# Turned weights in partition order, raw rows awaited three steps later, modes stored four samples at a time

## The chip, the cores and the metric

The kernel runs on one core of one Trainium2 chip. The metric is the device time of one execution in microseconds (us). The core has TensorE (PE, with PEld for its weight loads), VectorE (DVE), ScalarE (ACT), GpSimd (POOL) and SyncE (SP). In this kernel SP issues nearly all DMAs, in the order in which its program lists them, on one queue that all 16 DMA engines of the core serve.

## The reference

The input x has 16 samples of 32 channels and 256 x 256 pixels, in float32. There are two residual layers, and each adds to x what it computes from the group-normalised x.

```python
# layer 0: per sample, three 3x3 convolutions in a row; their weights are a softmax mix of 4 experts
x = x + _L0_conv_ref(_gn(x), w_c1, w_c2, weight1, weight2, weight3)
# layer 1: 2-D Hartley transform, 64 x 64 modes kept, channels mixed mode by mode, transformed back
x = x + _L1_conv_ref(_gn(x), weight, bias)
#   total = einsum('bixy,ioxy->boxy', x_even, kernel) + einsum('bixy,ioxy->boxy', x_odd, kernel_rev)
```

`weight` of layer 1 is a tensor (in, out, y, x) of 32 x 32 x 64 x 64. The mixing needs it with the in-channels on partitions and, for each mode, the out-channels side by side: (y, in, x, out). That transposition is called turning here.

## The kernel before

The program has four parts that follow one another, with a barrier between them.

**Convolutions** (`build_convs`, lines 62 to 692). A loop over the 16 samples; in it, 33 steps of two image rows for each of four row phases, so the 128 partitions hold 4 phases x 32 channels. In a step t TensorE makes three convolutions one behind the other (`conv`, line 352; matmuls at line 365), ACT and DVE split each result into two float16 parts (`hi` line 422, `lo` line 587), ACT copies the ring to a second ring with other rows (`copy_b`, lines 303 to 307), DVE adds the residual (`x1`, line 602) and POOL normalises the input (line 738). Beside this, DVE turns the weights of layer 1, four values of y in each sample. SP loads four raw rows, one for each y, into the 32-partition quarters of `w_rows` (line 233). DVE copies column 0 to column M behind the row (line 657), then turns `w_rows` into `w_cols[0]` in rising order (`turn_rising`, line 531, at step 5 of each of the 4 passes of the inner loop) and into `w_cols[1]` in falling order (`turn_falling`, line 536, at steps 27, 28, 30 and 31). SP stores both with one DMA each (line 274). The order of SP's work at the end of a sample is written out by hand: the last loads for the next sample, the two stores of turned weights, the four stores of the sample's last rows (line 279), and then, at the head of the next pass, the four raw rows of the next sample. DVE waits for them and for the stores of turned weights behind step 2 of that sample (lines 655 and 656):

```python
                step(n0, 2, ("C", 0, s, None))
                dve.wait_ge(turned_out, s * 32 + 1)
                dve.wait_ge(rows_here, s * 64 + 64)
                chain(nc.vector.tensor_copy(w_rows[:, :, M], w_rows[:, :, 0]), nb)
```

**Forward transform** (`build_forward`, line 855). Each sample is 8 groups of 4 channels, 1 MB each; SP loads them into four buffers `xt` (line 918). ACT and DVE split a group into `xh` and `xl` (lines 1135 and 1083), TensorE transforms along h and then along w, DVE takes the middle result (lines 1094 and 1096) and ACT writes the modes into `fs` (lines 1146 to 1148), one buffer for each half of a sample. SP stores a half with four DMAs of 128 KB (line 929), in pieces of 64 values (256 bytes). DVE fetches the scale of the next sample (line 1075) once in each sample. In sample 1 SP also loads the turned weights of the first two chunks of the next part (line 849).

**Mix** (`build_mix`, line 1183). 8 chunks of 4 pairs of mode rows, each in 4 steps of 16 matmuls (line 1264). A chunk needs 4 MB of turned weights (`wt`, two buffers; 16 DMAs of 32 partitions, line 849) and 2 MB of modes (`f_raw`, two buffers; 4 DMAs of 32 partitions, line 1222), and stores 1 MB (line 1228). The weights of chunk k are issued when the matmuls of chunk k - 2 are done (`made`). The modes of chunk k are issued when those of chunk k - 2 have been spread into `ft` (lines 1293 and 1304).

**Inverse transform** (`build_inverse`, line 1321). It reads x1 and the mixed modes and writes the output.

Of the kernel before, what the change touches and what calls it, by code (L numbers as in the profile page):

```python
# [22 lines left out]
P = 128  # L23
C = 32
# [4 lines left out]
Q = 4  # L29
CHUNK = 2  # L30
NCH = 33
# [30 lines left out]
def build_convs(nc, x, w_c1, w_c2, w1, w2, w3, mode_w, turned_d, consts, x1d, stats1_d, S):  # L62
# [4 lines left out]
    with ExitStack() as ctx:  # L67
# [103 lines left out]
        def _(sp):  # L171
# [56 lines left out]
            with sp.Fori(0, S) as s:  # L228
                nxt = sp.snap((s + 1) % S)
                n0 = sp.snap(s * NCH)  # L230
                sp.wait_ge(turned, s * 8 + 1)
                for j in range(4):
                    sp.dma_start(w_rows[j * C:(j + 1) * C, :, 0:M], mode_w[:, :, bass.ds(s * 4 + j, 1), :].rearrange("i o a x -> i o (a x)")
                                 ).then_inc(rows_here, 16)
                with sp.Fori(0, 3) as i:
                    ni = sp.snap(n0 + i * 6)
                    for k, buf in ((0, "A"), (1, "B")):
                        g = 1 + k

                        sp.wait_ge(x1_ready, ni + (3 * g + 1) + 1)  # L240
                        store_out(buf, s, i * 12 + (6 * g - 4))

                        sp.wait_ge(lo_ready[0], ni + (3 * g + 3) + 1)
                        load_x(buf, s, i * 12 + 6 * (g + 2), 6)
                        load_res(buf, s, i * 12 + (6 * (g + 2) - 4))
                        sp.wait_ge(stat_read, s * 8 + i * 2 + (k + 1))
                        load_stat(buf, nxt, i * 2 + (g + 1))
                for g, buf in ((7, "A"), (8, "B")):
                    sp.wait_ge(x1_ready, n0 + (3 * g + 1) + 1)
                    store_out(buf, s, 6 * g - 4)  # L250
                    sp.wait_ge(lo_ready[0], n0 + (3 * g + 3) + 1)
                    load_x(buf, s, 6 * (g + 2), 6 if g == 7 else 4)
                    load_res(buf, s, 6 * (g + 2) - 4)
                    if g == 7:

                        for q in range(Q):
                            b, n = edge(q)[0]
                            sp.dma_start(shifted(x1s, s, q, b, n), out["C"][q * C:(q + 1) * C, b:b + n, :]).then_inc(stored["C"], 16)
                        for q in range(Q):
                            b, n = edge(q)[1]  # L260
                            sp.dma_start(res["D"][q * C:(q + 1) * C, b:b + n, :], shifted(xs, s, q, 62 + b, n)).then_inc(res_here["D"], 16)
                        load_c(nxt)
                nxt2 = sp.snap((s + 2) % S)
                sp.wait_ge(stat_read, s * 8 + 8)
                sp.sem_inc(passed, 1)
                for g, buf, done in ((1, "A", 9), (2, "B", 10)):
                    sp.wait_ge(x1_ready, n0 + (3 * done + 1) + 1)
                    store_out(buf, s, 6 * done - 4)
                    load_x(buf, nxt, 6 * g, 6)
                    load_res(buf, nxt, 6 * g - 4)  # L270
                    load_stat(buf, nxt2, g - 1)
                sp.wait_ge(turned, s * 8 + 9)
# [3 lines left out]
                sp.wait_ge(x1_ready, n0 + NCH + 1)  # L276
                for q in range(Q):
                    b, n = edge(q)[1]
                    sp.dma_start(shifted(x1s, s, q, 62 + b, n), out["D"][q * C:(q + 1) * C, b:b + n, :]).then_inc(stored["D"], 16)
# [11 lines left out]
            sp.wait_ge(turned_out, 32 * S + 1)  # L291
# [171 lines left out]
        def _(dve):  # L463
# [185 lines left out]
            with dve.Fori(0, S) as s:  # L649
# [5 lines left out]
                dve.wait_ge(turned_out, s * 32 + 1)  # L655
                dve.wait_ge(rows_here, s * 64 + 64)
                chain(nc.vector.tensor_copy(w_rows[:, :, M], w_rows[:, :, 0]), nb)
                dve.sem_inc(passed, 1)
                with dve.Fori(0, 4) as i:
                    ni = dve.snap(n0 + i * 6)  # L660
                    for t in range(3, 9):
# [10 lines left out]
                        if t == 5:  # L672
                            turn_rising(i)
# [3 lines left out]
                for t in range(27, NCH + 2):  # L677
# [121 lines left out]
M = 64  # L799
# [35 lines left out]
ROWS = 4  # L835
# [5 lines left out]
def load_weights(engine, turned_d, k, part, half, wt, here):  # L841
# [10 lines left out]
W_DMAS = 16 * ROWS * 4  # L852


def build_forward(nc, x1d, stats_d, spec, f_d, fm_d, turned_d, wt, S):
# [7 lines left out]
    NX = 4  # L863
    with ExitStack() as ctx:
# [29 lines left out]
        fs = [sb(f"fs{i}", [P, 2, 4, P]) for i in range(2)]  # L894
# [15 lines left out]
        fv = f_d.rearrange("m t (g c) r s x -> m t s c r g x", c=4)  # L910

        @block.sync
        def _(sp):
# [11 lines left out]
            def store(half, s, last_n):  # L925
# [7 lines left out]
            def sample(s, before, n):  # L933
                for g in range(8):
                    sp.wait_ge(lo_ready, 2 * n + (2 * (8 + g - NX) + 2))
                    load(s, g)
                    if isinstance(s, int):
                        some_weights(g)
                    if g == 4:
                        store(0, before, n + 3)  # L940
                    if g == 7:
                        store(1, before, n + 7)

            def some_weights(g):
                load_weights(sp, turned_d, g // 4, g // 2 % 2, g % 2, wt[g // 4], w_here)

            sample(1, 0, 0)
            with sp.Fori(0, S - 2) as k:
                before = sp.snap(k + 1)
                sample(sp.snap(k + 2), before, sp.snap(before * 8))  # L950
            store(0, S - 1, (S - 1) * 8 + 3)
            store(1, S - 1, (S - 1) * 8 + 7)
            for b in range(NX):
                sp.wait_ge(x_here[b], 16 * 2 * S)
            for half in range(2):
                sp.wait_ge(f_out[half], 64 * S + 1)
            sp.wait_ge(mid_out, 16 * S + 1)
            sp.wait_ge(w_here, 2 * W_DMAS)
# [168 lines left out]
        def _(act):  # L1127
# [10 lines left out]
            def take_f(g, n, s):  # L1138
# [11 lines left out]
            def sample(s, even, last):  # L1150
# [6 lines left out]
                for g in range(9):  # L1157
# [4 lines left out]
                    if g:  # L1162
                        take_f(g - 1, n0 + (g - 1), s)
# [343 lines left out]
```

## Time and profile before

| | us |
|---|---|
| median of three runs | 4900.0 |
| the three runs | 4899.5, 4900.0, 4906.57 |
| the profiled execution | 4891.78 |
| its span, first to last instruction | 4890.0 |

In the profiled execution the four parts take from 0 to about 3452 us, to 3953 us, to 4192 us and to the end. A row of the timeline gives start, duration, engine, line, operation, output <- inputs, and in brackets how long the engine had been idle before and which instruction or transfer ended that. In a table of stretches "PEclk" is the clock granted to TensorE (1.00 is 2.4 GHz, 0.50 is 1.2 GHz), and "DMA share" the mean busy share of the 16 DMA engines, which may pass 1 where packets overlap.

### The profile page before, as it was taken

The page shows a single profiled execution, that of the slowest core. Times are in us where ns is not written, and L with a number is a line of the kernel's source. Part 1 is how long each engine was busy: PE and PEld are TensorE (multiplying, and loading weights), DVE is VectorE, ACT ScalarE, POOL GpSimd, SP SyncE. Part 2 cuts the span into 40 slices and gives each one's busy share as a digit, 9 for nine tenths or more (in the row PEclk, how much of TensorE's full clock was granted, in tenths as well). Part 3 has the DMA queues.
Part 4 walks back from the last instruction along what each step waited for, and adds up shares of the span by engine and source line. Part 5 has one row for each costly group of instructions (what it writes and reads, how often), then busy time and mean ns, then how long its engine had stood idle before and what let it go on. Part 6 is the DMA issues. An engine that isn't in the chain of part 4 may idle for free. (4 is left out here: it accounts for less than half of the span.)

```text
span 4890.0 us, 121018 instructions
## 1 busy us (share of the span) xinstructions
PE 4345.1 (89%) x40114; PEld 2691.7 (55%) x40114; DVE 2848.9 (58%) x4570; ACT 3288.5 (67%) x6225; POOL 1676.3 (34%) x1955
## 2 busy tenths in 40 slices
PE   5989989899998989989899998989578865899998
PEld 2545445444444545444444444544467765788887
DVE  4656556565555656555565555656589953465555
ACT  3878778777777877778787877877478863333333
POOL 3455454545545454454545545454100000000000
PEclk9999999999999999999999999999799987999999
DMA  5867777677766867676676776867899999899999
GB/s 146 194 162 179 175 183 171 163 183 171 187 167 164 195 159 186 169 188 167 162 188 168 181 175 161 196 160 179 247 336 350 348 225 233 312 407 403 407 407 379
DMA packets 710886, 1092.24 MB, mean 223 GB/s; under 512 B 184400, under 2 KB 582512, under 8 KB 650608
## 3 DMA queue, kind: packets, MB, share of 16 engines
q1 hardware_dynamic: 710000, 1090.82, 79.9%
q14 instruction: 95, 0.78, 0.1%
q8 instruction: 23, 0.38, 0.0%
q10 hardware_dynamic: 768, 0.26, 0.0%
HBM read 763.44 MB, written 327.43 MB: 223 GB/s over the span
## 5 line engine op out<-in xcount | busy, mean ns | idle before, releaser
L365 PE MATMUL bank<-ring_B,w_now 128*64 128x512 f16 (+1 forms) x14283 | 3117.8, 379 | 199.2 <-ACT ring_B L307 153.4
L365 PE MATMUL bank<-ring_A,w_now 128*64 128x512 f16 (+1 forms) x14283 | 3118.0, 379 | 0.0
L365 PEld LDWEIGHTS bank<-ring_B,w_now 128*64 128x64 f16 x14283 | 1550.9, 110 | 1576.6 <-ACT ring_B L307 148.9
L365 PEld LDWEIGHTS bank<-ring_A,w_now 128*64 128x64 f16 x14283 | 1553.8, 110 | 128.4 <-issue 1.9
L303 ACT COPY ring_B<-ring_A 64x516 f32<-64x516 f32 x1590 | 988.2, 622 | 713.7 <-DVE ring_A L598 640.1
L598 DVE SCALAR_TENSOR_TENSOR ring_A<-bank,ring_A 128x512 f16<-128x512 f32 (+1 forms) x1027 | 696.3, 678 | 1112.4 <-ACT ring_A L433 1100.1
L305 ACT COPY ring_B<-ring_A 64x516 f32<-64x516 f32 x1059 | 658.6, 622 | 12.3
L433 ACT ACTIVATE ring_A<-bank 128x512 f16<-128x512 f32 (+1 forms) x1027 | 597.7, 582 | 32.4 <-PE bank L365 27.6
L756 POOL TENSOR_TENSOR ring_A<-xn,ring_A 128x512 f16<-128x512 f32 x515 | 582.5, 1131 | 94.7 <-POOL xn L754 89.5
L1407 PE MATMUL i_ob<-i_back,i_u 128*128 128x256 f32 x2048 | 529.9, 382 | 9.1 <-ACT i_u L1433 4.7
L1462 DVE SCALAR_TENSOR_TENSOR i_ot<-i_ob,i_bias_bc,i_xt 128x512 f32<-128x512 f32 x512 | 365.0, 747 | 290.4 <-DMA i_xt<-x 148.8
L1433 ACT COPY i_u<-i_ub 128x256 f32<-128x256 f32 x512 | 189.9, 372 | 439.1 <-PE i_ub L1392 439.0
L753 POOL TENSOR_SCALAR ring_A<-x_in_B,norm_now 128x512 f16<-128x512 f32 x224 | 172.8, 771 | 835.9 <-DMA x_in_B<-in_x 451.8
L1407 PEld LDWEIGHTS i_ob<-i_back,i_u 128*128 128x128 f32 x2048 | 388.6, 191 | 70.6 <-ACT i_u L1433 15.3
L753 POOL TENSOR_SCALAR ring_A<-x_in_A,norm_now 128x512 f16<-128x512 f32 x240 | 185.1, 771 | 642.0 <-DMA x_in_A<-in_x 427.9
L1083 DVE SCALAR_TENSOR_TENSOR f_xl<-f_xt,f_scale_now,f_xh 128x1024 f16<-128x1024 f32 x256 | 316.4, 1277 | 65.9 <-ACT f_xh L1135 63.9
L1135 ACT ACTIVATE f_xh<-f_xt,f_scale_now 128x1024 f16<-128x1024 f32 x256 | 278.6, 1145 | 109.6 <-DMA f_xt<-x 72.6
L1392 PE MATMUL i_ub<-i_back,i_t 128*128 128x256 f32 x1026 | 306.9, 381 | 12.2 <-ACT i_t L1439 12.2
L991 PE MATMUL f_b<-f_cst,f_y 128*128 128x130 f32 x1024 | 160.4, 304 | 101.1 <-DVE f_y L1096 96.1
L1264 PE MATMUL m_bank<-m_wt,m_ft 128*128 128x128 f32 x1024 | 138.0, 305 | 98.4 <-DMA m_wt<-turned 63.8
L980 PE MATMUL f_b<-f_wave,f_xh 128*128 128x65 f16 x2048 | 217.0, 200 | 7.4 <-issue 7.4
L306 ACT COPY ring_B<-ring_A 64x258 f32<-64x258 f32 x531 | 216.1, 407 | 6.2
(160 smaller groups left out, 4536.2 us busy)
## 6 DMA issues: line engine op xcount, KB each, us to landing
f_xt<-x SPq DMA_DIRECT2D x128, 1024.0 KB, 7.1
i_xt<-x SPq DMA_DIRECT2D x128, 1024.0 KB, 16.0
out<-i_ot SPq DMA_DIRECT2D x128, 1024.0 KB, 14.2
st_in_A<-in_x SPq DMA_DIRECT2D x65, 1024.0 KB, 7.4
st_in_B<-in_x SPq DMA_DIRECT2D x65, 1024.0 KB, 7.7
x_in_A<-in_x SPq DMA_DIRECT2D x324, 192.0 KB, 3.9
res_A<-in_x SPq DMA_DIRECT2D x324, 192.0 KB, 5.1
res_B<-in_x SPq DMA_DIRECT2D x324, 192.0 KB, 4.9
```

What stands on the lines that cost most here:

```text
L303: engine(v(b, 1, s0, 2), v(a, 0, s0, 2))
L305: return engine(v(b, 0, s0, 2), v(a, 1, s0 - 1, 2))
L365: last = nc.tensor.matmul(dst[64 * half:64 * half + 64, 0:nb * IMG], w_now[n][:, w, 64 * dx:64 * dx + 64], r[side][:, kind, s0:s0 + nb, dx ...
L433: last = nc.scalar.activation(dst, src[:, b * IMG:(b + k) * IMG].rearrange("p (b w) -> p b w", b=k), ACT.Copy, scale=sc)
L598: last = nc.vector.scalar_tensor_tensor(at(1), src[:, b * IMG:(b + k) * IMG].rearrange("p (b w) -> p b w", b=k), sc, at(0), ALU.mult, ALU. ...
L753: nc.gpsimd.tensor_scalar(hi, src, norm_now[:, 0:1], norm_now[:, 1:2], ALU.mult, ALU.add).then_inc(hi_ready[0], 1)
L756: nc.gpsimd.tensor_tensor(lo, xn[:], hi, ALU.subtract).then_inc(lo_ready[0], 1)
L1083: nc.vector.scalar_tensor_tensor(part(xl[g % NX]), part(xt[g % NX]), scale_now[even][:, ch:ch + 1], part(xh[g % NX]), ALU.mult, ALU.subtra ...
L1135: nc.scalar.activation(part(xh[g % NX]), part(xt[g % NX]), ACT.Copy, scale=scale_now[even][:, ch:ch + 1]).then_inc(hi_ready, 1)
L1392: nc.tensor.matmul(ub[c % 2][:, 0:IMG], t2[c // 16][:, c % 16, :], back_h, start=True, stop=True).then_inc(u_ps, 1)
L1407: last = nc.tensor.matmul(ob[c % 4][:, a * IMG:(a + 1) * IMG], u[c % 2][:, a * P:(a + 1) * P], back_w, start=True, stop=True)
L1462: nc.vector.scalar_tensor_tensor(ot[b][:, c % 4, :], ob[c % 4][:], bias_bc[:, c:c + 1], xt[b][:, c % 4, :], ALU.add, ALU.add).then_inc(o_r ...
```

## The change

- The scratch tensor `turned` becomes [M/2 row pairs, 2 parts, 2 halves, C, M * C], so that one row pair holds the 128 partitions of a step of the mix in their order. The four row DMAs of a chunk become 1 MB each on 128 partitions, in place of 16 of 256 KB on 32 (the first row pair still takes three).
- The two stores of turned weights in a sample become eight, one for each y and order, from 32 partitions each. The raw rows of the second eight samples are fetched in falling order of y, so SP's loop is written as two loops of eight passes.
- DVE waits for raw rows and stored weights ahead of `turn_rising`, at step 5 in place of step 2, in each of the 4 passes. The copy of column 0 to column M moves to step 27, ahead of the first `turn_falling`.
- `fs` holds four samples, and a half is stored once in four samples, in pieces of 1 KB; `modes` has its first two axes exchanged. A chunk's modes are then one DMA of 2 MB on 128 partitions, in place of four of 512 KB on 32 (chunk 0: one of 1.5 MB and four small ones).

```diff
@@ build_convs, SP: `for half in range(2)` round the loop over samples
-                    sp.dma_start(w_rows[j * C:(j + 1) * C, :, 0:M], mode_w[:, :, bass.ds(s * 4 + j, 1), :] ...
+                        y = sp.snap((s * -ROWS + (3 * M // 2 - j)) % (M // 2) + M // 2) if half else s * ROWS + j
+                        sp.dma_start(w_rows[j * C:(j + 1) * C, :, 0:M], mode_w[:, :, bass.ds(y, 1), :] ...
...
-                for i in range(2):
-                    sp.dma_start(turned_d[i, bass.ds(s * 4, 4)].rearrange("y i x -> (y i) x"), w_cols[i].rearrange("p x o -> p (x o)")
-                                 ).then_inc(turned_out, 16)
+                    r0 = sp.snap(s * ROWS - half * (M // 2)) if half else s * ROWS
+                    for i, at in ((0, half), (1, 1 - half)):
+                        for j in range(ROWS):
+                            sp.dma_start(turned_d[bass.ds(r0 + j, 1), i, at].rearrange("a i x -> (a i) x"),
+                                         w_cols[i][j * C:(j + 1) * C].rearrange("p x o -> p (x o)")).then_inc(turned_out, 16)
@@ build_convs, DVE
-                dve.wait_ge(turned_out, s * 32 + 1)
-                dve.wait_ge(rows_here, s * 64 + 64)
-                chain(nc.vector.tensor_copy(w_rows[:, :, M], w_rows[:, :, 0]), nb)
-                dve.sem_inc(passed, 1)
...
                         if t == 5:
+                            dve.wait_ge(turned_out, s * 128 + 1)
+                            dve.wait_ge(rows_here, s * 64 + 64)
                             turn_rising(i)
...
+                    if t == 27:
+                        chain(nc.vector.tensor_copy(w_rows[:, :, M], w_rows[:, :, 0]), nb)
@@ load_weights
-    p = slice((2 * part + half) * C, (2 * part + half + 1) * C)
-    for t in range(ROWS):
-        r = ROWS * k + t
-        y = (M - r if half != part else r) if r else M // 2 * half
-        engine.dma_start(wt[p, t, :], turned_d[part, y]).then_inc(here, 16)
+    rows = turned_d[ROWS * k + t]
+    if k or t:
+        engine.dma_start(wt[:, t, :], rows.rearrange("a h i x -> (a h i) x")).then_inc(here, 16)
+        return
...
@@ build_forward
-        fs = [sb(f"fs{i}", [P, 2, 4, P]) for i in range(2)]
+        fs = [sb(f"fs{i}", [P, 2, 2, 4, NS, M]) for i in range(2)]
...
-                        sp.dma_start(fv[m, part, s].rearrange("c r g x -> (c r) g x")[:, 4 * half:4 * half + 4, :],
-                                     fs[half][:, m, :, part * M:(part + 1) * M]).then_inc(f_out[half], 16)
+                        sp.dma_start(fv[m, part, q].rearrange("c r g x -> (c r) g x")[:, 4 * half:4 * half + 4, :],
+                                     fs[half][:, m, part].rearrange("p g s x -> p g (s x)")).then_inc(f_out[half], 16)
...
-                if k == 0:
-                    act.wait_ge(f_out[half], s * 64 + 1)
+                if k == 0 and e == 0:
+                    act.wait_ge(f_out[half], q * 64 + 1)
@@ build_mix
-                        sp.dma_start(f_raw[k % 2][p, own:T].rearrange("p t b x -> p (t b x)"),
-                                     f_d[g, part, :, T * k + own:T * k + T].rearrange("i r b x -> i (r b x)")).then_inc(f_here[k % 2], 16)
+                sp.dma_start(f_raw[k % 2][:, own:T].rearrange("p t b x -> p (t b x)"),
+                             f_d[:, :, :, T * k + own:T * k + T].rearrange("a h i r b x -> (a h i) (r b x)")).then_inc(f_here[k % 2], 16)
...
-                    for part in range(2):
-                        for half in range(2):
-                            load_weights(sp, turned_d, k, part, half, wt[k % 2], w_here[k % 2])
+                    for t in range(T):
+                        load_weights(sp, turned_d, k, t, wt[k % 2], w_here[k % 2])
```

## Rows read from the trace of the kernel before

**Rows 1.** Busy time by stretch, one row per part of the program, columns named first.
```profile
core 0: us, PE busy (x) PEld busy (x) DVE busy (x) ACT busy (x) POOL busy (x), PEclk, DMA share, GB/s
0.00:3452.00 3452.00, 3159.14 (x28776) 1618.58 (x28776) 1956.97 (x3211) 2587.74 (x4863) 1669.97 (x1945) 0.98 0.73 175
3452.00:3953.00 501.00, 375.13 (x7240) 352.53 (x7240) 412.61 (x683) 367.51 (x688) 5.82 (x2) 0.90 0.96 320
3953.00:4192.00 239.00, 137.96 (x1024) 135.85 (x1024) 82.39 (x96) 106.06 (x96) 0.48 (x8) 0.79 0.93 213
```

**Rows 2.** Waits over the whole span: engine, line, releaser: us in total, times, longest.
```profile
PE bank L365 <- ACT ring_B L307: 153.4, 33, 8.5
...
DVE first L657 <- DMA first<-in_L_conv_weight: 124.1, 15, 8.5
```

**Rows 3.** Timeline of DVE where one sample begins, and at its later step 5.
```profile
1349.78 0.42 DVE L616 BATCH_NORM_STATS2 bn<-out_C 32x6 f32<-32x256 f32 x1
1358.43 0.20 DVE L657 COPY first<-first 128x32 f32<-128x32 f32 x1 [8.23 <-DMA first<-in_L_conv_weight]
...
1377.00 0.61 DVE L531 COPY first<-first  x1
```

**Rows 4.** Timeline of PE at the same place.
```profile
1362.46 0.64 PE L365 MATMUL bank<-ring_B,w_now 128*64 128x512 f16 x1 [8.20 <-ACT ring_B L307]
```

**Rows 5.** Line 365 alone by stretch, behind that stall and behind an earlier one.
```profile
1362.46:1367.46 5.00, 5.00 (x24) 2.12 (x26) 0.50 0.00 0
1367.46:1372.46 5.00, 5.00 (x48) 2.52 (x46) 0.97 0.00 0
1153.38:1155.80 2.42, 2.42 (x14) 1.08 (x12) 0.50 0.00 0
```

**Rows 6.** Timeline of SP's DMA issues at the same place: turned weights, last rows, raw rows.
```profile
1338.05 0.91 SPq L274 DMA_DIRECT2D turned<-first  x2
1341.50 1.84 SPq L279 DMA_DIRECT2D x<-out_D  x4
1348.89 4.77 SPq L233 DMA_DIRECT2D first<-in_L_conv_weight  x4
```

**Rows 7.** Timeline of DVE behind step 27 of the sample before.
```profile
1301.35 0.69 DVE L598 SCALAR_TENSOR_TENSOR ring_A<-bank,ring_A 128x512 f16<-128x512 f32 x1 [1.56 <-ACT ring_A L433]
```

**Rows 8.** Stretches in which mainly one kind of transfer runs; columns as in rows 1.
```profile
1346.00:1349.00 3.00, 2.72 (x26) 1.55 (x28) 1.05 (x2) 2.20 (x5) 2.53 (x4) 1.00 1.01 424
1353.50:1357.00 3.50, 0.76 (x8) 0.18 (x4) 0.00 (x0) 0.00 (x0) 1.12 (x1) 1.00 1.27 145
4030.00:4040.00 10.00, 0.89 (x7) 0.70 (x6) 2.61 (x3) 4.04 (x4) 0.00 (x0) 0.67 1.02 209
4300.00:4860.00 560.00, 551.69 (x2531) 479.47 (x2531) 319.06 (x473) 184.53 (x473) 0.00 (x0) 1.00 1.03 404
```

**Rows 9.** Twelve samples of the forward transform; columns as in rows 1.
```profile
3584.66:3909.72 325.06, 269.54 (x5430) 255.29 (x5431) 304.17 (x493) 275.04 (x517) 0.00 (x0) 0.96 1.00 348
```

**Rows 10.** Timeline of DVE, line 1075: samples 0, 2 and 14.
```profile
3486.75 0.17 DVE L1075 COPY f_scale_now<-f_norm 128x32 f32 x1
...
3580.97 0.17 DVE L1075 COPY f_scale_now<-f_norm 128x32 f32 x1
...
3905.53 0.17 DVE L1075 COPY f_scale_now<-f_norm 128x32 f32<-128x32 f32 x1
```

**Rows 11.** DMA issues of x from 3584.66 to 3909.72 us: count, KB each, median us to landing.
```profile
f_xt<-x SPq DMA_DIRECT2D x97, 1024.0 KB, 7.0
```

**Rows 12.** Timeline of PE in the mix: chunks 0 and 1, 3, and 7.
```profile
3969.47 31.70 PE L1264 MATMUL m_bank<-m_wt,m_ft 128*128 128x128 f32 x256 [19.52 <-DVE m_ft L1293]
...
4041.96 13.46 PE L1264 MATMUL m_bank<-m_wt,m_ft 128*128 128x128 f32 x96 [11.07 <-DMA m_wt<-turned]
...
4170.12 16.14 PE L1264 MATMUL m_bank<-m_wt,m_ft 128*128 128x128 f32 x128 [12.00 <-DMA m_wt<-turned]
```

**Rows 13.** Timeline of SP's issue of weights in the mix, chunk 2.
```profile
3986.91 7.34 SPq L849 DMA_DIRECT2D m_wt<-turned  x16
```

More of the change, by code:

```diff
@@ L227, in _ @@
             load_first(0, 1 % S)
[L228 to L272, printed above, removed]
-                for i in range(2):
-                    sp.dma_start(turned_d[i, bass.ds(s * 4, 4)].rearrange("y i x -> (y i) x"), w_cols[i].rearrange("p x o -> p (x o)")
-                                 ).then_inc(turned_out, 16)
[L276 to L279, printed above, removed]
@@ L838, with load_weights @@
 ROWS = 4
-def load_weights(engine, turned_d, k, part, half, wt, here):
-    p = slice((2 * part + half) * C, (2 * part + half + 1) * C)
-    for t in range(ROWS):
-        r = ROWS * k + t
-        y = (M - r if half != part else r) if r else M // 2 * half
-        engine.dma_start(wt[p, t, :], turned_d[part, y]).then_inc(here, 16)
-W_DMAS = 16 * ROWS * 4
+def load_weights(engine, turned_d, k, t, wt, here):
+    rows = turned_d[ROWS * k + t]
+    if k or t:
+        engine.dma_start(wt[:, t, :], rows.rearrange("a h i x -> (a h i) x")).then_inc(here, 16)
+        return
+    engine.dma_start(wt[0:2 * C, t, :], rows[0].rearrange("h i x -> (h i) x")).then_inc(here, 16)
+    for h in range(2):
+        engine.dma_start(wt[(2 + h) * C:(3 + h) * C, t, :], rows[1, 1 - h]).then_inc(here, 16)
+W_DMAS = 16 * ROWS
 def build_forward(nc, x1d, stats_d, spec, f_d, fm_d, turned_d, wt, S):
@@ L862, in build_forward @@
     ALU, ACT = mybir.AluOpType, mybir.ActivationFunctionType
-    NX = 4
+    NX, NS = 4, 4
     with ExitStack() as ctx:
@@ L924, in _, with store @@
                 load(0, g)
-            def store(half, s, last_n):
+            def store(half, q, last_n):
                 sp.wait_ge(f_ready, last_n + 3)
@@ L936, in sample @@
                     load(s, g)
-                    if isinstance(s, int):
+                    if isinstance(s, int) and s == 1:
                         some_weights(g)
[L939 to L942, printed above, removed]
+                    if g in (4, 7) and q is not None:
+                        store(g // 7, q, n + (3, 7)[g // 7])
             def some_weights(g):
[L945 to L952, printed above, removed]
+                load_weights(sp, turned_d, g // 4, g % 4, wt[g // 4], w_here)
+            for k in range(1, NS):
+                sample(k, (k - 1) * 8)
+            with sp.Fori(0, S // NS - 1) as q:
+                for k in range(NS):
+                    sample(sp.snap(q * NS + (NS + k)), sp.snap(q * (NS * 8) + (NS + k - 1) * 8), None if k else q)
+            store(0, S // NS - 1, (S - 1) * 8 + 3)
+            store(1, S // NS - 1, (S - 1) * 8 + 7)
             for b in range(NX):
@@ L1156, in sample @@
                 n0 = snap(s * 8)
+                even = e % 2
                 for g in range(9):
@@ L1175, in _ @@
                 hi(g, g, 1, 0)
-            with act.Fori(0, S // 2 - 1) as pair:
-                for even in range(2):
-                    sample(act.snap(pair * 2 + even), even, False)
-            sample(S - 2, 0, False)
-            sample(S - 1, 1, True)
+            with act.Fori(0, S // NS - 1) as q:
+                for e in range(NS):
+                    sample(act.snap(q * NS + e), q, e, False)
+            for e in range(NS):
+                sample(S - NS + e, S // NS - 1, e, e == NS - 1)
 def build_mix(nc, f_d, fm_d, turned_d, t_d, wt, back, bias_bc, spec, bias, S):
@@ L1215, in load_modes @@
             def load_modes(k):
-                for part in range(2):
-                    for g in range(2):
+                own = 0 if k else 1
+                for part in range(2 * own):
+                    for g, modes in ((0, f_d[part, 0, :, 0]), (1, fm_d[:, :, part * M:(part + 1) * M].rearrange("b i x -> i b x"))):
                         p = slice((2 * part + g) * C, (2 * part + g + 1) * C)
-                        own = 1 if g and not k else 0
-                        if own:
-                            sp.dma_start(f_raw[k % 2][p, 0], fm_d[:, :, part * M:(part + 1) * M].rearrange("b i x -> i b x")).then_inc(f_here[k % 2], 16)
-                        sp.dma_start(f_raw[k % 2][p, own:T].rearrange("p t b x -> p (t b x)"),
-                                     f_d[g, part, :, T * k + own:T * k + T].rearrange("i r b x -> i (r b x)")).then_inc(f_here[k % 2], 16)
+                        sp.dma_start(f_raw[k % 2][p, 0], modes).then_inc(f_here[k % 2], 16)
+                sp.dma_start(f_raw[k % 2][:, own:T].rearrange("p t b x -> p (t b x)"),
+                             f_d[:, :, :, T * k + own:T * k + T].rearrange("a h i r b x -> (a h i) (r b x)")).then_inc(f_here[k % 2], 16)
             def store(k):
```

74 lines of the change are left out of this document (60 added, 14 removed).

## The prediction

> **What bounds the kernel now.** I read the table by stretch first, because the four parts have different limits, then the waits, then the timeline where a wait falls. In the convolutions TensorE is busy for 3159 of 3452 us; in the forward transform and in the mix the DMA share is 0.96 and 0.93 [rows 1], and the inverse transform, at share 1.03 and 404 GB/s [rows 8], is not edited. So an edit of DVE's order counts in the first part only where TensorE stands still for it, and an edit of a transfer counts in the next two by the DMA time it frees.
>
> **Convolutions: the moved wait.** DVE stands at line 657 for the raw rows 15 times, 124.1 us in all [rows 2]. In the sample shown its last work before ends at 1350.2 and line 657 starts at 1358.43 [rows 3]. TensorE then starts again at 1362.46 after 8.20 us of nothing [rows 4], so the wait is on the path nearly in full. The clock adds to it: behind the stall 24 matmuls start in 5.00 us at a granted clock of 0.50 (1.2 GHz) against 48 in the next 5.00 us at 0.97, mostly 2.4 GHz; behind an earlier stall the slow time is 2.42 us [rows 5]. Half of 5.0 and of 2.4 is lost, 1.9 us on average (an estimate from two samples). The gain is 15 x (8.2 + 1.9) = 151 us.
>
> What is late next? The new wait stands ahead of line 531 at step 5. That line ran at 1377.0 [rows 3], some 8.8 us of which were the old wait and the copy, so DVE will reach it near 1368.2. The rows landed at about 1358.2. SP's queue ahead of them changes: two stores of turned weights become eight on 32 partitions. Their 2.1 MB moved at 424 GB/s [rows 8], in 5 us. The trace has no such store from 32 partitions; the nearest rows are the mix's 8 KB pieces into 32 partitions, 209 GB/s [rows 8], so the bounds are 5 and 10 us, and I take 10. Issuing takes 8 x 0.46 = 3.7 us in place of 0.9 [rows 6], up to 1341.8, which holds SP's next issue, the last rows at 1341.50, by 0.3 us. The raw rows run at about 145 GB/s [rows 8], 7 us for 1 MB, and cannot start before the stores ahead are through: they land at 1358.2 + 5 = 1363, and I allow 1 to 2 us more in the second half for its register work. DVE reaches them 3 to 5 us later still. Behind a DVE that did wait would stand the eviction of step 6, then ACT's copies, then TensorE. The four waits are met in all later passes; I cost them at nothing.
>
> A rule of the Trainium skill bears on those stores. "SBUF — State Buffer", section "Door 1: The DMA port swizzle (why `[64,N]` ≈ `[32,N]`)", says that 32 partitions reach only 8 of 16 ports, some 218 against 436 GB/s. An estimate from that page is 9.6 us for the stores, which speaks against this split and changes nothing while the cover lasts. The loads agree with 209 GB/s; no row shows a store.
>
> The copy of column 0 (0.20 us [rows 3]) with its link, together under 1 us, moves to step 27. The second eviction behind it was preceded by 1.56 us of idle DVE [rows 7], which covers it. Without that cover it would cost up to 16 us. At the end of the part the slower stores hold the last rows, and with them the barrier, by 5 us once. Convolutions: -151 + 5 = -146 us (bounds -165, with 2.55 us of clock each time, and -100, a third of the wait kept).
>
> **Forward transform.** The 8.4 MB of weights in sample 1 move from 32 to 128 partitions: at 209 GB/s 40 us, at 404 GB/s 21 us [rows 8]. The modes of the first samples (1 MB each, 256-byte pieces, near 145 GB/s, 7 us) leave this stretch altogether, since nothing is stored before sample 3 is done. From line 1075 of sample 0 to that of sample 2 took 94.2 us [rows 10], in a part with a DMA share of 0.96 [rows 1]. Without the 19 us and two samples' modes (14 us) it takes 61 us; two samples of DVE work are 51 us, so DMA still sets it. Gain 33 us, lower bound 15 (weights no faster).
>
> Then 12 samples took 324.6 us [rows 10], 27.05 each. DVE was busy 304.2 of 325.1 us [rows 9], 25.3 each, so at most 1.7 x 12 = 20 us can go before DVE is the bound. Against that stands the burst: a half's store is 2.1 MB once in four samples, in front of the next load of x. A load is due about three groups after its buffer is free, 3 x 25.3 / 8 = 9.5 us, and lands in 7.0 us [rows 11], so 2.5 us are covered. The 1 KB piece from 128 partitions is in no row. With 404 GB/s the burst takes 5.2 us and six of them stall 6 x 2.7 = 16 us (net gain 4); with 145 GB/s 14.5 us, 6 x 12 = 72 us (net loss 52). Larger pieces lie nearer to the former; with 300 GB/s (an estimate between the two) it is 7 us, 27 us of stalls, net loss 7. The 7.0 us was under a saturated queue, so the cover is better than that, and I take 0. The last store, 2.1 MB in place of 0.5, adds 5 us ahead of the barrier. Forward: -33 + 0 + 5 = -28 us (bounds -40 and +40).
>
> **Mix.** Chunks 3 to 7 start 32.0 us apart ((4170.12 - 4041.96) / 4), each behind 10 to 12 us for weights [rows 12]. A chunk moves 4.19 MB of weights, 2.10 MB of modes and 1.05 MB of output. The first two go on 32 partitions at 209 GB/s [rows 8], 30 us, and that is the spacing. On 128 partitions at 404 GB/s [rows 8] the 7.34 MB take 18.2 us; compute alone took 31.7 / 2 = 15.9 us [rows 12], so DMA still sets it. Weights of chunk 2, issued at 3986.91 [rows 13], land at 3997.3; an output and the modes follow, to 4005; the weights of chunk 3, issued when chunk 1 is done at 4001.2 [rows 12], land at 4016. Chunk 7 then starts at 4016 + 4 x 18.2 = 4089, not 4170: -81 us. If the rate were no more than 350 GB/s, near what the forward part reaches [rows 9], the spacing would be 21 us and the gain 68. Issuing 4 DMAs in place of 16 frees 5 us of SP's 7.3 [rows 13], behind other transfers. Chunk 0's modes may come 2 to 4 us sooner; left out.
>
> The Trainium skill sees a lower ceiling: "DMA: Bandwidth & Descriptors", section "Where 436 GB/s comes from", says that HBM gives a core about 358 GB/s. By that page a chunk takes 20.5 us and the mix gains 70. The trace disagrees with 404 GB/s over 560 us, and the measurement decides.
>
> **Sum.** -146 - 28 - 81 = -255 us. The profiled execution has a span of 4890.0 and 4891.8 in all, 8 below the median of 4900.0; subtracted from either, it leaves 4637 or 4645. I forecast 4645.
>
> **Rivals.**
> 1. *The bursts of modes cost what their size says.* The forward part then stalls six times for up to 12 us. For it: the DMA share there is 1.00. Against it: DVE's margin and larger pieces. At 225 GB/s the burst is 9.3 us, 41 us of stalls less 20: 4666; at 145 GB/s 4697.
> 2. *The wait only moves*: raw rows come after DVE is at step 5, and line 531 waits. For it: 2.1 MB a sample now stand ahead of them at half the rate. Against it: 3 to 5 us of cover. With 5 us of wait and its clock loss kept, 15 x 7 = 105: 4750; with 2 us, 4690.
> 3. *128 partitions do not double the rate*, because the memory side and not the partitions sets 209 GB/s; the edit then does not do what it says. The mix and the weights of sample 1 gain nothing: 4645 + 81 + 19 = 4745.
> 4. *Slower than before.* One mechanism: the eight stores at the end of a sample clog the queue, so that DVE waits at step 5 for longer than it did. It decides from a wait of 255 / 15 = 17 us, rows landing 22 us later than I think, the stores at 2.1 MB / 32 us = 66 GB/s. No row is that slow. At 50 GB/s it is 10 us a sample more than break-even: 5050.
>
> **How the numbers follow.** The forecast has 0.70 (its own range 4610 to 4680), rival 1 0.12, rival 2 0.09, rival 3 0.06, rival 4 0.03. The range 4605 to 4715 holds the forecast, rival 1 and the near half of rival 2. A measurement of this kernel can tell 0.2% (10 us) from no change. Faster 0.95; same 0.02, the far end of rival 2; slower 0.03, rival 4.
>
> **What would show it.** Right: line 531 with no idle time before it, TensorE's stall at a sample's start gone and the granted clock full there, samples 10 us shorter; forward samples near 25.5 us with a few stalls next to stores; chunks of the mix 18 us apart at 400 GB/s. Wrong: a wait for raw rows at line 531, ACT waiting for x in runs of four samples, or the mix still near 210 GB/s.

## The result, and the profile after

| | before | changed | forecast of the changed kernel |
|---|---|---|---|
| median of the runs | 4901.2 us | 4665.9 us, ratio 0.952 (95% interval 0.950 to 0.954) | 4645, range 4605 to 4715 |
| span of the profiled execution | 4890.0 | 4672.7 | |
| convolutions | 3452.7 | 3323.0 (-129.7) | -146 |
| forward transform | 502.0 | 494.2 (-7.8) | -28 |
| mix | 237.3 | 152.6 (-84.7) | -81 |
| inverse transform, not edited | 698.0 | 703.0 (+5.0) | 0 |

The parts are cut where SP issues the first load of the next one. The kernel is faster by 235 us where 255 were forecast. The two profiled spans differ by 217.3: the profiled execution of the changed kernel (4674.5 us) lies 9 us above its median, that of the kernel before (4891.8 us) 9 below. The same kernel profiled once more (run after_again, below) gave 3316.4, 494.1, 153.1 and 698.8, with 4664.4 as the median.

Busy time by part, the changed kernel; beside [rows 1], the mix has lost the largest share.

```profile
core 0: us, PE busy (x) PEld busy (x) DVE busy (x) ACT busy (x) POOL busy (x), PEclk, DMA share, GB/s
0.00:3322.98 3322.98, 3139.66 (x28776) 1614.55 (x28776) 1956.23 (x3211) 2585.21 (x4863) 1675.94 (x1945) 1.00 0.76 182
3322.98:3817.14 494.16, 372.44 (x7240) 349.48 (x7240) 413.16 (x683) 368.46 (x688) 5.84 (x3) 0.91 0.89 325
3817.14:3969.70 152.56, 122.50 (x1024) 121.07 (x1024) 83.35 (x96) 107.25 (x96) 0.47 (x8) 0.90 0.82 333
```

**Convolutions.** To see where TensorE's time went, the same 26850 matmuls (15 samples, from one sample's end to the last's) are laid side by side: PE's waits (engine, line, releaser: us in total, times, longest), and in a second fence PE's busy time (stretch, length, busy and matmuls, clock, DMA share, GB/s). First the kernel before:

```profile
PE bank L365 <- ACT ring_B L307: 150.7, 32, 8.5
PE prep_ps L346 <- POOL gapb L715: 26.4, 15, 2.1
...
PE bank L365 <- ACT ring_B L305: 11.9, 41, 0.4
```

```profile
291.39:3442.64 3151.25, 2932.80 (x26850) 0.98 0.73 175
```

The changed kernel:

```profile
PE bank L370 <- ACT ring_B L312: 30.0, 25, 1.9
PE prep_ps L351 <- POOL gapb L720: 29.5, 15, 2.3
PE bank L370 <- ACT ring_B L310: 18.9, 59, 0.4
```

```profile
289.74:3312.93 3023.19, 2914.79 (x26850) 1.00 0.76 182
```

The stall behind the raw rows is gone (150.7 to 30.0: -120.7). The same matmuls were busy for 18.0 us less, at a granted clock of 1.00 in place of 0.98. Two small waits grew by 10.1 us together. The sum, -128.6, is what the 15 samples became shorter by (3151.25 to 3023.19, 128.1). Line 689, the copy at its new place, has no wait, and line 536 (531 before) has none in any of its 64 passes; one of them in the changed kernel's DVE timeline, where [rows 3] had 8.23 us at line 657:

```profile
1119.49 0.69 DVE L625 BATCH_NORM_STATS2 bn<-out_A 128x512 f32 x1 [0.15 <-DVE out_A L615]
1120.11 0.63 DVE L536 COPY first<-first  x1
```

And the transfers of the same sample (stretch, length, clock, DMA share, GB/s): the stores from 32 partitions by themselves (the load ahead of them has landed at 1098.2), the raw rows, and nothing in flight behind them.

```profile
1098.50:1101.00 2.50, 1.00 1.03 426
...
1103.00:1111.00 8.00, 1.00 1.02 146
...
1112.00:1113.00 1.00, 1.00 0.00 0
```

The rows are there at 1112.3 and line 536 comes at 1120.1: 7.8 us of cover. Over the 15 samples the cover, from the landing of the last raw row to line 536, is 5.2 to 9.1 us, 6.5 on average.

**Forward transform.** Line 1082 (1075 before, [rows 10]) marks the samples; DVE's timeline for samples 0, 2, 3, 4, 5, 6 and 14.

```profile
3357.36 0.17 DVE L1082 COPY f_scale_now<-f_norm 128x32 f32 x1
...
3424.10 0.17 DVE L1082 COPY f_scale_now<-f_norm 128x32 f32 x1
...
3450.98 0.17 DVE L1082 COPY f_scale_now<-f_norm 128x32 f32 x1
...
3478.20 0.17 DVE L1082 COPY f_scale_now<-f_norm 128x32 f32 x1
...
3512.05 0.17 DVE L1082 COPY f_scale_now<-f_norm 128x32 f32 x1
...
3538.89 0.17 DVE L1082 COPY f_scale_now<-f_norm 128x32 f32 x1
...
3764.37 0.17 DVE L1082 COPY f_scale_now<-f_norm 128x32 f32<-128x32 f32 x1
```

From the mark of sample 0 to that of sample 2 are 66.7 us (94.2 before); below this is called "samples 0 to 2". Then one sample in four, the one in which the modes are stored, takes 33.9 us (later 32.5 and 32.1), the others 26.5 to 27.2: 340.3 us for twelve in place of 324.6. In the long sample ACT waits for x, as its timeline shows:

```profile
3494.68 2.19 ACT L1142 ACTIVATE f_xh<-f_xt,f_scale_now 128x1024 f16<-128x1024 f32 x2 [4.47 <-DMA f_xt<-x]
```

TensorE then has nothing to do for 3.9 us, and its clock falls to 0.50, the 1.2 GHz level. Stretches of 2 us, columns as in [rows 1]:

```profile
3496.00:3498.00 2.00, 0.00 (x0) 0.00 (x0) 2.00 (x2) 2.00 (x5) 0.00 (x0) 1.00 1.01 426
3498.00:3500.00 2.00, 0.87 (x4) 0.87 (x5) 2.00 (x5) 2.00 (x5) 0.00 (x0) 0.61 1.04 410
3500.00:3502.00 2.00, 2.00 (x24) 1.94 (x24) 2.00 (x5) 2.00 (x4) 0.00 (x0) 0.50 0.95 373
```

In a sample without stores DVE still waits for ACT once, at the sample's end, and just before that ACT has stood 2.35 us for TensorE's last product of the sample. A row of ACT's timeline, one of DVE's, and the same wait of DVE in twelve samples of the kernel before (us in total, times, longest):

```profile
3532.47 0.37 ACT L1153 ACTIVATE f_fs<-f_b,f_rs_now 128x128 f32<-128x128 f32 x1 [2.35 <-PE f_b L998]
...
3535.76 2.48 DVE L1090 SCALAR_TENSOR_TENSOR f_xl<-f_xt,f_scale_now,f_xh 128x1024 f16<-128x1024 f32 x2 [1.41 <-ACT f_xh L1142]
...
DVE f_xl L1083 <- ACT f_xh L1135: 19.3, 14, 1.8
```

**Mix.** PE's timeline for chunks 3 and 7 (compare [rows 12]), and, in a second fence, 40 us between them (length, PE busy, clock, DMA share, GB/s).

```profile
3877.98 10.98 PE L1270 MATMUL m_bank<-m_wt,m_ft 128*128 128x128 f32 x96 [2.40 <-DMA m_wt<-turned]
...
3949.43 7.75 PE L1270 MATMUL m_bank<-m_wt,m_ft 128*128 128x128 f32 x67 [2.34 <-DMA m_wt<-turned]
```

```profile
3881.00:3901.00 20.00, 17.11 (x128) 0.83 0.99 418
3901.00:3921.00 20.00, 17.67 (x145) 0.91 1.01 426
```

Four chunks in 71.45 us are 17.9 each (32.0 before), the waits for weights at most 2.4 us (10 to 12 before), the rate 418 to 426 GB/s.

### The profile page after: what moved, and what is told of

Its sections match the earlier page's. It is cut to its first block and busy times, and to the rows that moved or that the text cites. A ratio compares the mean times of both kernels' runs of the same rounds, so it can differ in the third digit from the quotient of the medians.

```text
span 4672.7 us, 120829 instructions
## 1 busy us (share of the span) xinstructions
PE 4307.3 (92%) x40114; PEld 2667.3 (57%) x40114; DVE 2849.6 (61%) x4570; ACT 3288.7 (70%) x6225; POOL 1682.3 (36%) x1955
## 5 line engine op out<-in xcount | busy, mean ns | idle before, releaser
L370 PEld LDWEIGHTS bank<-ring_A,w_now 128*64 128x64 f16 x14283 | 1536.3, 109 | 11.1
L1090 DVE SCALAR_TENSOR_TENSOR f_xl<-f_xt,f_scale_now,f_xh 128x1024 f16<-128x1024 f32 x256 | 316.3, 1277 | 51.3 <-ACT f_xh L1142 49.4
L1398 PEld LDWEIGHTS i_ub<-i_back,i_t 128*128 128x128 f32 x1026 | 195.5, 191 | 39.1 <-ACT i_t L1445 12.4
```

Source lines behind the costliest of these rows:

```text
L370: last = nc.tensor.matmul(dst[64 * half:64 * half + 64, 0:nb * IMG], w_now[n][:, w, 64 * dx:64 * dx + 64], r[side][:, kind, s0:s0 + nb, dx ...
L1090: nc.vector.scalar_tensor_tensor(part(xl[g % NX]), part(xt[g % NX]), scale_now[even][:, ch:ch + 1], part(xh[g % NX]), ALU.mult, ALU.subtra ...
L1398: nc.tensor.matmul(ub[c % 2][:, 0:IMG], t2[c // 16][:, c % 16, :], back_h, start=True, stop=True).then_inc(u_ps, 1)
```

## The experiments

Each is compared with the changed kernel (4665.9 us, 4664.4 in after_again). The table has each kernel's median, its ratio to the kernel before with the 95% interval, and the parts of its profiled execution in us.

| run | median | ratio | conv. | forward | mix | inverse |
|---|---|---|---|---|---|---|
| wait_only | 4757.3 | 0.971 (0.970 to 0.973) | 3317.8 | 508.1 | 236.5 | 702.0 |
| wait_step2 | 4832.7 | 0.987 (0.985 to 0.989) | 3489.4 | 494.4 | 151.0 | 697.9 |
| w32_block | 4766.4 | 0.973 (0.970 to 0.976) | 3319.4 | 528.6 | 227.4 | 697.3 |
| w32_turn | 4746.1 | 0.970 (0.968 to 0.973) | 3323.2 | 510.6 | 206.9 | 688.2 |
| spread | 4652.4 | 0.950 (0.949 to 0.952) | 3321.9 | 482.2 | 153.8 | 695.5 |
| ns1 | 4655.3 | 0.951 (0.949 to 0.952) | 3313.1 | 481.2 | 152.5 | 697.4 |
| ns2 | 4649.3 | 0.950 (0.948 to 0.951) | 3317.4 | 483.1 | 150.4 | 693.9 |
| spread_w | 4640.3 | 0.947 (0.946 to 0.949) | 3320.3 | 473.3 | 151.2 | 701.4 |
| best_ns1 | 4645.6 | 0.949 (0.947 to 0.950) | 3322.1 | 472.8 | 151.5 | 697.6 |
| best_ns2 | 4647.7 | 0.949 (0.948 to 0.950) | 3322.4 | 477.1 | 154.6 | 700.1 |
| after_again | 4664.4 | 0.953 (0.951 to 0.954) | 3316.4 | 494.1 | 153.1 | 698.8 |

### The wait, alone and undone

wait_only: the kernel before, with DVE's edit alone.

```diff
                 step(n0, 2, ("C", 0, s, None))
-                dve.wait_ge(turned_out, s * 32 + 1)
-                dve.wait_ge(rows_here, s * 64 + 64)
-                chain(nc.vector.tensor_copy(w_rows[:, :, M], w_rows[:, :, 0]), nb)
-                dve.sem_inc(passed, 1)
...
                         if t == 5:
+                            dve.wait_ge(turned_out, s * 32 + 1)
+                            dve.wait_ge(rows_here, s * 64 + 64)
                             turn_rising(i)
...
+                    if t == 27:
+                        chain(nc.vector.tensor_copy(w_rows[:, :, M], w_rows[:, :, 0]), nb)
```

> The kernel before with one edit of the change: the wait for raw rows and the copy of column 0 moved to step 5 and step 27; the two stores on 128 partitions, the loads of weights and the modes stay as they were. With the wait put back and the eight stores kept, DVE waited 10.8 us a sample in place of the 8.2 of the kernel before. Theory: the move alone makes the gain of the convolutions, and the new stores only cost time under its cover: 15 x 8.5 = 128 us less than before, about 4770, the convolutions ending at 3323 as in the changed kernel; the forward part and the mix stay at 502 and 237 us. Rival: the eight stores have a part in the gain: the convolutions end later than 3335.

Measured: 4757.3 (the theory had 4770), convolutions 3317.8, samples 201.19 us long against 201.55 in the changed kernel and 210.08 before; forward 508.1, mix 236.5. The move alone makes the whole gain of the first part, and the eight stores have no share in it.

wait_step2: the changed kernel, with the wait and the copy back behind step 2 (the same lines the other way round, with 128 in place of 32).

> The changed kernel with the wait for raw rows and the copy of column 0 put back to their old place, between steps 2 and 3; the eight stores and all else stay. In the changed kernel's trace the eight stores of one sample move at 418 to 434 GB/s and the rows have landed 12.6 us after TensorE's restart at that boundary (1111.5 against 1098.93); in the kernel before they landed 11.9 us after it. Theory: the wait alone made the gain in the convolutions, and comes back as it was, about 8.9 us on DVE and 8.5 to 9.5 us of a sample's time: 15 x 8.5 to 15 x 9.5 = 130 to 140 us more than the changed kernel, 4795 to 4805. Rival: stores from 32 partitions delay the rows, and the wait comes back longer than before, 13 us: 15 x 13 = 195 more, 4860. Rival: the samples got shorter by something else than the wait: under 100 more.

Measured: 4832.7, 167 us more, between the first theory (130 to 140) and its rival (195). The samples take 212.5 us, not 210.1, so the wait that comes back is longer than the old one. The waits over the whole span:

```profile
PE bank L370 <- ACT ring_B L312: 191.5, 34, 12.0
...
DVE first L662 <- DMA first<-in_L_conv_weight: 162.0, 15, 12.0
```

SP's issues at one boundary between samples:

```profile
1349.67 3.87 SPq L279 DMA_DIRECT2D turned<-first  x8
1353.79 3.81 SPq L284 DMA_DIRECT2D x<-out_D  x4
1364.22 3.37 SPq L235 DMA_DIRECT2D first<-in_L_conv_weight  x4
```

162.0 / 15 is 10.8 us a sample against 8.3 [rows 2]. It is not the transfers that are late: from 1363 to 1364 us nothing moved (0 GB/s). It is SP: from its first store of turned weights to its first raw row are 14.6 us against 10.8 [rows 6]. Of these 3.7 us, 0.7 lie ahead of the last rows, 2.0 in their issue (3.8 us against 1.8), and 1.1 behind it, where SP goes back to the head of its loop: from its branch to its next instruction it takes 6.2 us here, 5.1 before. At the one boundary where SP doesn't go back but on into the second loop, that gap is 0.04 us, and DVE waited 8.6 us there, 9.7 to 12.0 at the 14 others. The register work of the second half isn't the cause: from store to raw row its boundaries take 14.3 us on average, those of the first half 14.5. The eight stores, with SP's loop in two halves, thus cost 2.5 us a sample, which the cover at step 5 hides entirely.

### The partitions of a load

Both runs split each 1 MB load of weights into four of 256 KB on 32 partitions; nothing else changes but semaphore counts.

```diff
+def load_piece(engine, turned_d, k, t, j, wt, here):
+    a, h = j // 2, j % 2
+    if a and not (k or t):
+        h = 1 - h
+    engine.dma_start(wt[j * C:(j + 1) * C, t, :], turned_d[ROWS * k + t][a, h]).then_inc(here, 16)
+
+def load_weights(engine, turned_d, k, i, wt, here):
+    for o in range(4):
+        t, j = o, i        # w32_turn: t, j = i, o
+        load_piece(engine, turned_d, k, t, j, wt, here)
```

> The changed kernel, its layout and its modes kept, but each load of weights for 128 partitions (1 MB) split into four for 32 partitions (256 KB each), in the old order: the four rows of one group of 32 partitions one after the other, then the next group. Theory A, a transfer that touches 32 partitions runs at 209 GB/s whatever stands around it: a chunk's 4.19 MB take 20 us and the other 3.15 MB 7.5 us, so chunks of the mix start 27.5 us apart and not 17.1, about 5.5 x 10.4 = 57 us more, and sample 1 of the forward part some 15 to 19 us more: 4735 to 4745. Theory B, the order of transfers over the partitions sets the rate (four in a row on the same 32): the same here, 4735 to 4745. Theory C, the old rate came from the memory side and the new layout cured it: no change, 4666.

> The same 32-partition loads of 256 KB, but the four groups of partitions take turns: one row for all four groups, then the next row. Theory A, a transfer that touches 32 partitions runs at 209 GB/s whatever stands around it: as with the blocks, 4735 to 4745. Theory B, the transfers in flight together must cover the partitions, as the eight stores of turned weights do (they alternate over four groups and move at 418 to 434 GB/s): chunks 17 to 19 us apart, 4666 to 4680. Theory C: 4666.

Measured: 4766.4 and 4746.1. Chunks 3 to 7 of the mix start 31.6 and 27.0 us apart. Stretches in which mostly weights move (length, PE busy, clock, DMA share, GB/s), first in blocks, then taking turns:

```profile
3903.00:3923.00 20.00, 12.38 (x108) 0.84 1.02 216
3933.00:3953.00 20.00, 12.05 (x92) 0.91 1.01 201
```

```profile
3864.00:3879.00 15.00, 11.66 (x105) 1.00 1.02 219
...
3919.00:3934.00 15.00, 9.03 (x65) 0.89 1.01 218
```

A load into 32 partitions moves at 201 to 219 GB/s with the DMA engines fully busy, in either order, in the new layout too. So the memory side, rival 3 of the prediction, is out: the same bytes on 128 partitions move at 418 to 426. Taking turns came out as theory A had it (27.5 us a chunk, 4735 to 4745), and theory B's 17 to 19 us are refuted. In blocks the chunks are 4 us further apart and the time is 21 us above theory A's range, so the order seems to matter a little; the intervals of the two runs overlap. In blocks, samples 0 to 2 of the forward part took 103.1 us, though no modes are stored there. The kernel before took 94.2, and wait_only, with the same forward code, 99.2, so some of this is variation; the rest is open.

### The bursts of modes

spread: one store of modes behind each load of x.

```diff
-                    if g in (4, 7) and q is not None:
-                        store(g // 7, q, n + (3, 7)[g // 7])
+                    i = g - 2 + 8 * k
+                    if q is not None and 0 <= i < 8:
+                        if i % 4 == 0:
+                            sp.wait_ge(f_ready, n + (3 + i) + 3)
+                        store_piece(i, q)
```

> The changed kernel, but the eight stores of modes of four samples are no longer issued four and four: one goes behind each load of x, from the third load of the next sample on. Theory: the bursts cost the forward part 6 us for each four samples (samples without them take 26.85 us in the changed kernel, the one with them 32.1 to 33.9), as a load of x stands behind 2.1 MB; behind 0.5 MB it comes in time. Three bursts are gone: 15 to 18 us less than the changed kernel, 4648 to 4651. Rival: the stall is the sum of traffic near the ceiling of the queue (1.5 MB for each 3.3 us would be 470 GB/s, and it moves at 420): half the gain, 4657. Rival: ACT then waits for the last stores before it may write the buffer again: no gain, 4666.

Measured: 4652.4, forward 482.2, 12 us less. The long samples take 29.5, 29.0 and 29.1 us in place of 33.9, 32.5 and 32.1. What is left has changed its kind; ACT's waits from 3400 to 3800 us:

```profile
ACT f_fs L1158 <- DMA modes<-f_fs: 12.1, 6, 3.2
...
ACT f_xh L1147 <- DMA f_xt<-x: 7.0, 5, 2.1
```

In the changed kernel the same two are 1.8 and 14.8 us. Loads of x now come nearly in time, but the last store of each half is late for the buffer's next use: the burst theory with a part of the last rival.

ns1 and ns2: modes stored per sample as before, and two samples together (`NX, NS = 4, 2`; for ns1 also the loops of SP and ACT go by the sample).

> The changed kernel with modes stored per sample as before (256-byte pieces, 0.5 MB for each half), in the new order of the axes; weights and all else as changed. Theory (bursts): steady samples take about 27 us each with no burst, 12 x 27.05 = 325 in place of 340; the first samples have their modes to store again, 70 to 80 in place of 67; the end 3 to 4 us less. Forward 480 to 490 in place of 494, the whole 4652 to 4662. Rival: storing four samples together does save DMA time in every sample, as the change means it to: forward 500, the whole 4672 or more.

> The changed kernel with the modes of two samples stored together, not four (512-byte pieces, 1 MB for each half). Theory (bursts): 1 MB ahead of a load of x takes 2.5 us at 420 GB/s, about what the cover is, so a burst costs 0 to 2 us and not 6; forward 478 to 485 in place of 494, the whole 4650 to 4657. Rival: the price goes by the bytes in all and not by the size of a burst, twice as many bursts of half the price: 4666.

Measured: forward 481.2 and 483.1. With ns1 twelve steady samples take 325.1 us (340.3 with four together), samples 0 to 2 72.8 (66.7), the end 49.4 (52.8). With ns2: 329.3, 68.5 and 50.9. So storing four together costs 15 us in the steady samples and 3 at the end, and gives back 6 at the start; it is a loss of 13 us in all, of the 494 us that the part takes. That small pieces would hold the steady samples is refuted: they take 27.1 us either way.

### Versions made of it

spread_w: as spread, with the pieces issued a load earlier and the weights over samples 1 to 3. best_ns1 and best_ns2: ns1 and ns2 with the weights over samples 1 to 8 and 1 to 7. The edits that matter:

```diff
# spread_w
-                    if isinstance(s, int) and s == 1:
-                        some_weights(g)
+                    if isinstance(s, int) and ((s - 1) * 8 + g) % 3 == 0:
+                        some_weights(((s - 1) * 8 + g) // 3)
+                    for i in {2: (0, 1), 3: (2,), 4: (3,), 6: (4, 5), 7: (6,), 8: (7,)}.get(g + 8 * k, ()) if q is not None else ():
# best_ns1
+                    if isinstance(s, int) and g == 1:
+                        some_weights(s - 1)
```

> As the run in which one store of modes follows each load of x, with two edits: in each half the stores are issued a load earlier (two behind the first load, then one and one), and the weights of sample 1 are spread over samples 1 to 3, one load of 1 MB behind every third load of x. In that run the samples with stores still took 29.0 to 29.5 us against 26.85, and ACT waited 12.1 us for the last stores of a half; samples 0 to 2 took 65.4 us. Theory: with the stores earlier the samples take 26.9 to 28, 3 to 6 us less in three of them; the weights no longer crowd sample 1: four samples' loads and weights are 42 MB, 100 us at 420 GB/s, under 4 x 26.85, so samples 0 to 2 take 54 to 58 us, 8 to 11 less: 4636 to 4641. Rival: the first samples are held by something else than the weights: 4648.

> A version made of what the runs showed: the changed kernel with modes stored per sample as before (256-byte pieces), and the 8.4 MB of weights not in sample 1 but 1 MB in each of samples 1 to 8, behind the second load of x. With modes per sample the steady samples took 325.1 us for 12 and the end 49.4, but samples 0 to 2 took 72.8; with the weights spread over three samples, samples 0 to 2 took 55.9. Theory (the weights crowd sample 1, and nothing else holds it): samples 0 to 2 take 54 to 58 us, the others 27 each, forward 34 + 56 + 325 + 49 = 464 us against 494.2 in the changed kernel: 4634 to 4640. Rival: 1 MB of weights in the same sample as 1 MB of modes in 256-byte pieces costs 2 us in each of eight samples: forward 475 to 480, 4648.

> The changed kernel with the modes of two samples stored together and the weights spread over samples 1 to 7 (two loads of 1 MB in sample 1, one in each later). With two samples together, 12 steady samples took 329.3 us, samples 0 to 2 68.5, the end 50.9. Theory: samples 0 to 2 take 54 to 58 us, the rest as it was: forward 34 + 56 + 329 + 51 = 470, 4636 to 4644, and no better than modes per sample with the same weights. Rival: 512-byte pieces leave more room for the weights than 256-byte ones, and this is the faster of the two by 5 us or more.

> The changed kernel itself, beside the two versions made from it, to see what its parts vary by from run to run: the inverse part, which no kernel here changes, took 688 to 703 us in ten profiles. Expected: 4666, forward 494, mix 151 to 153, convolutions 3313 to 3323.

Measured: forward 473.3, 472.8 and 477.1 against 494.1. Samples 0 to 2 take 55.9, 57.3 and 56.7 us, as the theories had it (54 to 58): the crowd of weights in sample 1 had held them. But weights beside modes cost about 1 us in each sample that has both (best_ns1: 331.5 us for twelve against 325.1 in ns1), so its forward part came 9 us above the theory and below the rival's 475 to 480. best_ns2 came 7 us above its theory (477.1 against 470) and wasn't the faster of the two, as its rival had it. In spread_w the stores still cost 1.6 to 4.7 us a burst (31.5, 28.5, 28.5 us). The ratios of spread_w (0.946 to 0.949) and of the changed kernel in after_again (0.951 to 0.954), both to the kernel before, do not touch: spread_w is 24 us better than the changed kernel, and its median is the lowest here. Between spread_w, best_ns1 and best_ns2 the intervals overlap.

## Why the prediction was right or wrong

**The wait: right, with two terms mis-sized.** The stall was put at 15 x 8.2 = 123 us and measured 120.7. The clock was put at 15 x 1.9 = 28 and measured 18.0. The average of two samples was fair for the slow stretches themselves: behind the 15 stalls TensorE was busy for 63 us below full clock, half of which is 32. But in the changed kernel four of 15 samples lose the clock elsewhere, behind TensorE's wait for the gap statistics (line 351), which grew from 26.4 / 15 = 1.76 us on average to 29.5 / 15 = 1.97. Two samples, 20 us around that wait (PE busy and matmuls, clock, DMA share, GB/s):

```profile
1859.45:1879.45 20.00, 18.04 (x164) 1.00 0.51 111
2060.49:2080.49 20.00, 18.05 (x150) 0.91 0.40 91
```

14 matmuls fewer start in the second; the four samples are 1 to 2 us longer than the others. Why the clock falls in some samples and not in others with the same stall isn't shown. In after_again one sample of 15 loses it, and the same matmuls were busy for 23.4 us less than before; the remaining 5 of the 28 are open.

```profile
290.46:3305.63 3015.17, 2909.39 (x26850) 1.00 0.76 183
```

The 10.1 us of small waits that grew are a term that the prediction didn't have. The 7.0 us at line 310 (305 before) come with the wait's move: 17.7 us in wait_only, 9.2 in wait_step2, 11.9 before. The wait for the gap statistics is 26.5 to 29.5 us in after, after_again, wait_only and ns1, 26.4 before and 26.9 in wait_step2, too near to each other to call. That the long stall had covered the first is likely but not shown.

**The stores: the wrong end of a bound.** For 32 partitions I took 10 us from the nearest row, a load at 209 GB/s [rows 8]; the stores move at 426, the other end, 5 us. So the cover is 5.2 to 9.1 us and not 3 to 5, and the 5 us at the end of the part aren't there (from the last sample's statistics to the next part are 10.05 us, 10.08 before). The Trainium skill's rule ("SBUF — State Buffer", "Door 1: The DMA port swizzle (why `[64,N]` ≈ `[32,N]`)") is borne out for loads by w32_block and w32_turn (201 to 219 GB/s), and not for these stores (426). The issue I put at 0.3 us cost more than that: but for the boundary between SP's two loops, the raw rows start 12.7 to 15.7 us behind the first store in the changed kernel, 10.2 to 11.3 before. The second half's boundaries are the later ones by 1.0 us on average, the lower end of the 1 to 2 us allowed for it; wait_step2 doesn't show that difference.

**The forward part: -28 forecast, -7.8 measured.** The start was nearly right (-27.5 of -33; against wait_only, the same forward code once more, it is -32.5), the end too (+3.6 of +5). The step that failed is the steady one: "at most 1.7 x 12 = 20 us can go before DVE is the bound" took DVE's busy time [rows 9] for the floor. There is a second floor above it: once a sample DVE waits 1.4 us for ACT, which is held at the sample's end, and samples without stores take 26.85, not 25.35. The samples of before, at 27.05, were nearly on it already, so there were 2 us to gain in twelve samples, and the burst to lose. The burst itself went as costed: the mechanism is 2.1 MB ahead of a load with too little cover. I had put it at 16 us for 404 GB/s and 27 us for 300, the rate I took; in one burst the 1 KB pieces move at 384 GB/s, and three samples of 5 to 7 us more are 18.

```profile
3485.00:3489.00 4.00, 1.00 1.08 384
```

Set off against a gain that wasn't there, I took 0; it is +15.7.

**The mix: right.** -81 forecast, -84.7 measured; spacing 18.2 forecast, 17.9 measured, at 418 to 426 GB/s in place of 404. w32_block shows which edit it is: with the weights in 16 pieces on 32 partitions again, 74.8 us of the gain go, which leaves about 10 for the loads of modes in one piece; in w32_turn 54.3 us go. The DMA engines are fully busy in both, so it is the transfers and not the number of issues. The ceiling of 358 GB/s that the Trainium skill names ("DMA: Bandwidth & Descriptors", "Where 436 GB/s comes from") is passed here too, by 418 to 426 GB/s.

**The rivals.** 2, the wait only moves: no wait at line 536. 3, 128 partitions don't double the rate: they do. 4, the queue clogged for 17 us, shows in no run. 1, the bursts, happened, at a price near the smaller of the two I gave it (15.7 us where it had 21 and 52); its 4666 is the measured time, but by chance, since the convolutions are 16 us short of the forecast (10 in after_again) and that isn't its doing.

## What to carry to other kernels

A wait moved behind work that doesn't need it gives its full length only if the transfer is there by the new place: measure the cover, and don't count on all of the stall (here 7 to 10 of 121 us came back as small waits). Busy time of the engine that leads is not the floor of a pipeline; look in a sample that nothing disturbs for the wait that recurs once in each, before gain is booked against it. Larger pieces stored in bursts help nothing where small ones were hidden; put each store behind a load, and spread one-time loads over several samples.

## What the runs showed of the hardware that I had not expected

Direction matters for a transfer that touches 32 partitions: stores of 256 KB in 8 KB pieces, four groups of partitions taking turns, move at 426 GB/s, loads of the same size and order at 218 to 219 (w32_turn). Whether a longer run of stores from one group would stay fast wasn't tried.

SP's way back to the head of a long loop costs time on every pass: from its branch to its next instruction 5.1 to 5.5 us in the kernel before and 5.4 to 8.0 in the changed one, against 0.04 where it goes on into the second loop. The raw rows that DVE once waited for were the first issue behind that gap; issuing them ahead of it wasn't tried.

The inverse part, the same in every kernel here, took 688 to 703 us in 13 profiles, and samples 0 to 2 of the forward part 94.2 and 99.2 us with the same code. A difference of a few us in one part between two profiled executions is therefore no finding by itself, and the +5.0 us of the profiled pair is within it.
